# Second mixture of experts: from all 17 experts on every token to tiles of tokens sorted by expert

**Profiler page.** The page is one execution under the profiler, slowest core; times in us unless marked ns, Lnnn a source line. Parts: engine busy times, 40 slices in busy tenths (PEclk is TensorE's granted clock), DMA queues, the critical chain, the costliest instruction groups (busy, mean ns, idle before and its releaser), DMA issues.

```text
span 1700.1 us, 30323 instructions
## 1 busy us (share of the span) xinstructions
PE 1358.8 (80%) x9380; PEld 1110.5 (65%) x9380; DVE 1087.6 (64%) x3984; ACT 844.9 (50%) x1857; POOL 511.8 (30%) x476
## 2 busy tenths in 40 slices
PE   3998699998379994566845889888888988888898
PEld 2454345554279994344634888877788887778887
DVE  2466467766535443576435777777787777778766
ACT  1988588888056662111123445445444544544443
POOL 0001533223435553000025232333233233323320
PEclk8999799999689997688855999999899999989999
DMA  2885211000257772123500000000000000000000
GB/s 85 232 242 170 106 39 39 30 19 17 59 175 242 236 222 80 63 94 115 182 19 15 10 19 18 13 18 5 18 18 18 18 13 18 5 18 18 4 5 9
DMA packets 75018, 115.91 MB, mean 68 GB/s; under 512 B 9524, under 2 KB 61414, under 8 KB 74540
## 3 DMA queue, kind: packets, MB, share of 16 engines
q1 hardware_dynamic: 67492, 102.50, 19.5%
q0 software_dynamic: 7168, 11.75, 2.0%
q10 hardware_dynamic: 264, 0.50, 0.1%
HBM read 68.32 MB, written 46.36 MB: 67 GB/s over the span
## 4 chain that ended last, share of the span: by engine, by line
issue 31%; POOL 9%; PE 5%; DVE 3%; ACT 2%; POOLq 0%; DVEq 0%; ACTq 0%
POOL crs L1223 2%; PE bank L1366 2%; POOL acc L1260 1%; PE bank L1374 1%; POOL x L1246 1%; POOL h_all L1248 1%; POOL x L1230 1%; POOL x L1228 1%; POOL h_all L1238 1%; DVE cst L187 1%; DVE h_all L1672 1%; PE bank L1329 0%; DVE cmv L191 0%; DVE xn L1541 0%; PE bank L1338 0%
## 5 line engine op out<-in xcount | busy, mean ns | idle before, releaser
L703 ACT ACTIVATE arena<-hk,hq 128x325 f32<-128x325 f32 x656 | 302.3, 552 | 0.0
L1374 PE MATMUL bank<-wdn,hid 128*128 128x128 f32 x1632 | 244.9, 289 | 23.1 <-DVE h_all L1672 23.1
L1374 PEld LDWEIGHTS bank<-wdn,hid 128*128 128x128 f32 x1632 | 225.8, 203 | 33.2 <-DVE h_all L1672 21.2
L1460 ACT ACTIVATE gate<-bank 128x325 f32<-128x325 f32 x272 | 118.2, 440 | 241.1 <-PE bank L1366 239.9
L1366 PE MATMUL bank<-x_hi,wgu_hi 128*128 128x326 f32 x544 | 204.0, 375 | 30.6 <-DVE hid L1659 29.7
L1659 DVE TENSOR_TENSOR hid<-gate,bank 128x325 f32<-128x325 f32 x272 | 133.6, 492 | 135.1 <-ACT gate L1460 115.6
L1366 PE MATMUL bank<-x_lo,wgu_hi 128*128 128x326 f32 x544 | 176.5, 324 | 0.0
L1366 PE MATMUL bank<-x_hi,wgu_lo 128*128 128x326 f32 x544 | 176.0, 324 | 0.0
L1672 DVE SCALAR_TENSOR_TENSOR h_all<-bank,combm,h_all 128x128 f32 (+1 forms) x576 | 165.2, 342 | 3.7 <-PE bank L1374 3.5
L528 PE MATMUL bank<-arena,wa 128*32 128x325 f32 x1312 | 148.3, 455 | 0.0
L1263 POOL TENSOR_TENSOR grs<-gve,neghalf 128x24 f32<-128x24 f32 x16 | 71.2, 4447 | 236.7 <-DVE gve L1565 236.7
(11 more groups left out here) (269 smaller groups left out, 2855.1 us busy)
## 6 DMA issues: line engine op xcount, KB each, us to landing
arena<-in_w SPq DMA_DIRECT2D x48, 578.0 KB, 3.9
xs_d<-arena SPq DMA_DIRECT2D x21, 1040.0 KB, 13.6
patch<-in_patches SPq DMA_DIRECT2D x16, 454.0 KB
arena<-xs_d SPq DMA_DIRECT2D x48, 130.0 KB
arena<-y_d SPq DMA_DIRECT2D x16, 207.0 KB
o_d<-arena SPq DMA_DIRECT2D x16, 204.0 KB
o_in<-o_d SPq DMA_DIRECT2D x16, 204.0 KB, 2.5
src_d<-arena SPq DMA_DIRECT2D x16, 192.0 KB
```

The costliest lines, as they stand in the source:

```text
L703: last = nc.scalar.activation(th[:, (NQUAD * b + q) % NQ, n - first, :], hk[:, b % 2, :], ACT.Tanh, bias=hq[:, b % 2, GROUPS[n]:GROUPS[n] ...
L1374: last = nc.tensor.matmul(z_ps[e % 2][:, c * D:(c + 1) * D], hid1[:, e % 3, c * P:(c + 1) * P], wdn[:, e, :], start=True, stop=True)
L1460: nc.scalar.activation(gate[:, e % 2, :], gu_ps[2 * (e % 2)][:, 0:S], ACT.Silu).then_inc(gate_ok.sem, 1)
```

**Old kernel.**

| | value |
|---|---|
| profiled execution, its own time | 1701.97 us |
| its span | 1700.1 us |
| first mixture's tiles (48) | about 486 to 661 us |
| decay products of layer 1 | 830.49 to 854 us |
| warm-up without experts | to 932.7 us |
| stretch 950 to 1500 us: PE / DVE / ACT / POOL busy | 87% / 77% / 47% / 33% |
| granted TensorE clock in it | 0.93 |
| granted TensorE clock 880 to 900, 900 to 950 us | 0.67, 0.65 |
| busiest engine over the span | PE, 1358.8 us (80%) |
| DMA, mean over the span | 68 GB/s |

**Reference program.**

```python
# layer 1, after the retention o (8 heads of 16) of src
o = silu(g) * group_norm(o); x = ln(src + o @ wo.T + bo)
h = ln(gelu(x @ fc1_w.T + fc1_b)) @ fc2_w.T + fc2_b       # 128 -> 512 -> 128
x = h_residual + ln(x + h)                                # then the mixture on xn = normalised x
aff = sigmoid(xn @ gate_w.T)                              # 16 affinities
top3 = top_k(aff + expert_bias, 3); w = aff[top3] / sum(aff[top3])
out = x + swiglu(xn, shared) + sum(w[k] * swiglu(xn, expert[top3[k]]) for k in range(3))
# swiglu: 128 -> 2*128, silu(gate) * up, 128 -> 128
```

**Modification.** The layer 1 block becomes three passes, all unrolled over the images.

1. A pass of B + 5 = 21 steps. A step holds the group norm of image s, the projection and first layer norm of s-1, the feed-forward and second norm of s-2, the third norm, router and shared expert of s-3, the choice of experts and the places of the rows of s-4, and nine indirect DMAs that scatter the rows of s-5 into `xs1_d`, sorted by expert.
2. 76 tiles of 256 sorted rows, each with the weights of its expert in fp32, loaded by an index; each tile's results go by two indirect DMAs to `y1_d`, at the place of their token and choice.
3. A pass over the images that reads the three results of each token, weighs and adds them, and stores the output.

The small weights of layer 1 come in one packed array `wl`, loaded in attention step 4. `xs1_d` (16 experts times 5376 rows of 131 numbers) is filled with a marker in attention steps 5 and later, 42 DMAs. Buffers of attention now lie in `v_all`.

```diff
+K1 = 3; NS1 = NC * K1; XW1 = D + 3; CAP1 = -(-B * S // TM) * TM
+NT1 = (K1 * B * S - E1) // TM + E1
@@ sync, attention
+                        elif b >= 5 and chunk1 < NZ1:
+                            sp.dma_start(fill1[:, chunk1, :]..., unused1[:]...).then_inc(zeroed1.sem, 16)
+                    if b == 4:
+                        sp.dma_start(wl.tile[:], t["wl"]).then_inc(w_late.sem, 16)
@@ gpsimd, pass 1 and the tiles
+                for s in range(B + LAG):
+                    f1, f2, g, sc = s - 1, s - 2, s - 3, s - 5
+                    scatter(sc, 0, 2)
+                    root(g, hve, hrs, hvar_ok, hrstd_ok)
+                    scatter(sc, 2, 4)
+                    root(f1, ave, ars, avar_ok, arstd_ok)
+                    scatter(sc, 4, 6)
+                    root(f2, fve, frs, lvar_ok, lrstd_ok)
+                    scatter(sc, 6, NS1)
+                    root(f2, cve, crs, cvar_ok, crstd_ok)
+                    residual(f2)
+                for i in range(NT1):
+                    need(pool, goal1_ok, i, 1)
+                    need(pool, y1_ok, i, 1, waited)
+                    for j in range(2):
...
+                        pool.indirect_dma_start(y1_d, at, y_t[:, i % NYS, j * D:(j + 1) * D], None).then_inc(y1_saved[i % NYS].sem, 16)
@@ tensor: place, pass 1, a tile
+                        nc.tensor.matmul(banks[7][:, 0:NS1 * E1], tri[:], m, start=True, stop=False, skip_group_check=True)
+                        for j in range(1, NS1):
+                            nc.tensor.matmul(banks[7][:, j * E1:NS1 * E1], ones[:], m[:, 0:(NS1 - j) * E1], start=False, stop=False, skip_group_check=True)
+                        nc.tensor.matmul(banks[7][:, 0:NS1 * E1], ones[:], seen[:, b % 2]..., start=False, stop=True,
...
+                for s in range(B + LAG):
+                    f1, f2, g, tk = s - 1, s - 2, s - 3, s - 4
+                    widen(f2, 0)
+                    widen(f2, 1)
+                    turn_out(f1)
+                    widen(f2, 2)
+                    widen(f2, 3)
+                    project(f1)
+                    turn_rows(g)
+                    place(tk)
+                    route(g)
+                    shared_up(g)
+                    narrow(f2)
+                    turn_hat(f1)
+                    turn_back(f1)
+                    shared_down(g)
...
+                    for k in range(2):
+                        last = nc.tensor.matmul(banks[2 + i % 2][:, k * TM:(k + 1) * TM], w_t[:, i % NW1, k * F1:(k + 1) * F1], xT_t[:, i % 2, :], start=True, stop=True)
...
+                    for j in range(2):
+                        last = nc.tensor.matmul(banks[4 + i % 2][:, j * D:(j + 1) * D], h_t[:, i % 2, j * P:(j + 1) * P], w_t[:, i % NW1, 2 * F1:], start=True, stop=True)
@@ scalar, pass 1 (order of a step)
+                    gelu(f2, 0)
+                    gelu(f2, 1)
+                    copy(f1, oT[:], banks[0][:, 0:SP], oT_full, oT_ok)
+                    gelu(f2, 2)
+                    gelu(f2, 3)
+                    normalise(g, [xr[:, g % NX, c, 0:D] for c in range(NC)], ..., hrs, hnm, hnm_ok, xr_ok)
+                    gelu_squares(f2)
+                    copy(g, xT[:], banks[4][:, 0:SP], xT_full, xT_ok)
+                    normalise(f1, [x_pre[:, c, :] for c in range(NC)], ..., ars, anm, anm_ok, xhat_ok)
+                    copy(g, aff[:, g % 2]..., banks[4][:, SP:SP + NC * E1], rt_full, aff_ok, ACT.Sigmoid)
+                    copy(g, gate[:, 0:S], banks[5][:, 0:S], gu_full, silu_ok, ACT.Silu)
+                    gates(z)
+                    turned_hat(f1)
+                    copy(f1, x1c[:]..., banks[0][:, 0:SP], back_full, x1c_ok)
+                    copy(z, sq[:], og[:, z % 2], centred, sq_ok, ACT.Square)
+                    normalise(f2, [x2[:, c, :] for c in range(NC)], ..., crs, cnm, cnm_ok, x2_ok)
+                    copy(z, gsd[:], gve[:], gve_ok, gsd_ok, ACT.Sqrt)
@@ vector, pass 1 (order of a step) and pass 3
+                    gated(f1)
+                    choose(tk)
+                    residual_stats(g)
+                    weigh(tk)
+                    shift(g, means[2], hrs, hnm, hrstd_ok, hnm_ok)
+                    add_source(f1)
+                    positions(tk)
+                    centre(z)
+                    shift(f1, means[0], ars, anm, arstd_ok, anm_ok)
+                    wide_stats(f2)
+                    shared_hidden(g)
+                    mix_in(f2)
+                    spread(z)
+                    add_shared(g)
+                    shift(f2, means[1], crs, cnm, crstd_ok, cnm_ok)
...
+                for b in range(B):
+                    dve.wait_ge(yg1_here[b % NYG].sem, 32 * (b // NYG + 1))
+                    for k in range(K1):
+                        for c in range(NC):
+                            last = nc.vector.scalar_tensor_tensor(h1(b, c), yg1[:, b % NYG, k, c * D:(c + 1) * D], w_all[:, b, c, k:k + 1], h1(b, c), ALU.mult, ALU.add)
```

More of the change, by code:

```diff
@@ L63 @@
 NOWHERE = 2 * B * P * NC
-BY_ACT = (3, 5, 7, 9)
+K1 = 3
+NS1 = NC * K1
+XW1 = D + 3
+CAP1 = -(-B * S // TM) * TM
+NT1 = (K1 * B * S - E1) // TM + E1
+NJ1 = CAP1 // TM
+NOWHERE1 = B * P * NC * K1
 class Signal:
@@ new lines, in program, with after @@
+            NYG = 4
+            yg1 = sb1("yg1", [P, NYG, K1, SP])
+            def after(old, total, per=1):
+                return Signal(old.sem, per, old.start + total)
+            head_full, head_free = after(f_full, 6 * B, NC), after(f_free, 6 * B, NC)
+            parts_here = [signal(f"parts_here{j}", 48) for j in range(NI)]
+            c_order = signal("c_order")
+            centred, sq_ok, gve_ok, gsd_ok, sg_ok, og_ok = (after(fvar_ok, B), after(frstd_ok, B), after(xf_ok, B), after(hbias_ok, B), after(nmax_ok, B), after(exp_ok, B))
@@ new lines, in program @@
+            seen_ok, place_full, place_read, slot_ok = (signal(n) for n in ("seen_ok", "place_full", "place_read", "slot_ok"))
+            put1 = [after(s, 16 * K0 * len(range(j, B, 4)), 16 * NS1) for j, s in enumerate(scattered)]
+            cnt1_full, tables1_ok = signal("cnt1_full"), signal("tables1_ok")
+            w1_here = [after(s, 32 * len(range(j, B, NY)), 16) for j, s in enumerate(yg_here)] + [after(w_here[4], 16 * len(range(4, NT0, NW)), 16)]
+            x1_here = [after(s, 16 * len(range(j % NR, B, NR)), 16) for j, s in enumerate((*src_put, *g_put[0:2]))]
@@ new lines, in program @@
+            xt1_full, xt1_ok, up1_full, silu1_ok = after(xt_full, NT0), after(xhi_done, NT0), after(up_full, 2 * NT0), after(whi_done, NT0)
+            hid1_ok, y1_full, y1_ok, goal1_ok = after(wlo_done, NT0), after(y_full, NT0), after(y_ok, NT0), after(goal_ok, NT0)
+            y1_saved = [after(s, 32 * len(range(j, NT0, NYS)), 32) for j, s in enumerate(y_saved)]
+            yg1_here = [signal(f"yg1_here{j}", 32) for j in range(NYG)]
+            cleared, summed, out_ok = signal("cleared"), signal("summed"), signal("out_ok", 32)
@@ new lines, in tokens @@
+                def tokens(i):
+                    r = sp.value_load(xidx1[0:1, i:i + 1], min_val=0, max_val=E1 * CAP1 // 2)
+                    sp.dma_start(x_t[:, i % NW1].rearrange("p j n -> p (j n)"), xs1_pairs[bass.ds(r, P), :]).then_inc(x1_here[i % NW1].sem, 16)
+                sp.wait_ge(tables1_ok.sem, 1)
+                for i in range(NW1):
+                    weights(i)
+                for j, s in enumerate(put1):
+                    sp.wait_ge(s.sem, s.at(len(range(j, B, NX)), 0))
@@ new lines, in _, with results @@
+                for i in range(NW1):
+                    tokens(i)
+                for i in range(NT1 - NW1):
+                    need(sp, goal1_ok, i, 1)
+                    need(sp, xt1_full, i, 1)
+                    tokens(i + NW1)
+                    need(sp, y1_full, i, 1)
+                    weights(i + NW1)
+                y_rows = y1_d[0:NOWHERE1, :].rearrange("(b p k c) d -> b p k (c d)", b=B, k=K1, c=NC)
+                def results(b):
+                    if b >= NYG:
+                        sp.wait_ge(summed.sem, b - NYG + 1)
+                    sp.dma_start(yg1[0:LAST, b % NYG], y_rows[b, 0:LAST]).then_inc(yg1_here[b % NYG].sem, 16)
+                    sp.dma_start(yg1[LAST:P, b % NYG, :, 0:2 * D], y_rows[b, LAST:P, :, 0:2 * D]).then_inc(yg1_here[b % NYG].sem, 16)
@@ new lines, in _ @@
+                sp.wait_ge(cleared.sem, 1)
+                for j, s in enumerate(y1_saved):
+                    sp.wait_ge(s.sem, s.at(len(range(j, NT1, NYS)), 0))
+                for b in range(NYG):
+                    results(b)
+                for b in range(B):
+                    sp.wait_ge(summed.sem, summed.at(b, 1))
+                    if b + NYG < B:
+                        results(b + NYG)
+                    h3 = h_all[:, b * SP:(b + 1) * SP].rearrange("p (c d) -> p c d", c=NC)
+                    sp.dma_start(out[b, 0:2 * P, :].rearrange("(c p) d -> p c d", p=P), h3[:, 0:2, :]).then_inc(out_ok.sem, 16)
```

(150 more changed lines are left out.)

914 lines of the change are left out of this document (386 added, 528 removed).

**Effect.** Change in run time: +15.8%.

The changed kernel takes 1985.19 us (median of 4 runs, 1983.01 to 1990.52) against 1716.05 us (1712.12 to 1717.27) for the kernel before on the same chip: ratio 1.158, 95% interval 1.155 to 1.161. It lies far above the predicted range of 1650 to 1800 us.

A forecast was written before the change was run, and what follows sets the result against it. After the change the first pass's dependency chain was to decide, no engine being full: start 862, pass 580, change 13, tiles 196, drain and loads 12, additions and store 56, together 1719; with profiling offset 1735 us, range 1650 to 1800.

The forecast's parts named there:

- the sum of 1719 us for the span: Whole profiled span: start, first pass, change to the tiles, tiles, drain and loads, additions and last store; 1719 against 1700 us.
- the start of layer 1's steps: Where attention and the first mixture are over and the first pass begins: put at 862 us.
- The marker's 42 DMAs lie in attention steps and cost little: Marker fills in attention: claimed to cost little, with no time of their own in the sum.
- The first pass: Layer 1's first pass: no engine full, fixed orders chain five images; 34 us a full step, about 580 us.
- the clock may fall: First pass: the clock may fall with TensorE under two thirds busy; no size given.
- The tiles: 76 tiles: two GpSimd indirect DMAs each, 1.26 us apart, at least 192 us; TensorE, about 1.8 us a tile, hides.
- The end: After the tiles: drain and loads 12 us, additions and last store 56 us.
- The 53 us for the additions alone: Last pass: nine weighed additions per image at 346 ns, 16 images, about 53 us.
- The strongest way to the other side: First pass: chain overlaps more, a step takes 29 us, pass about 500 us, kernel 1655 us; faster had chance 0.41.

**Why the prediction was wrong.**

**Main cause.** The prediction, 1735 us with slower as the likelier side, was off by 250 us because it priced two groups of DMAs at almost nothing. First, the last pass reads each image's results in loads of 69 and 59 rows, and took 12.2 us an image for 2.7 us of additions. With the same bytes in loads of 128, 64 and 5 rows an image took 2.7 us, and the pass, from first to last addition, 43.8 us instead of 185.2; with the 59 rows alone cut into 48 and 11 an image took 5.2 us. Both fit loads that are dealt to as many of the 16 DMA engines as divide their rows, 3 for 69 rows and 1 for 59, so that one engine carries 307 KB an image (138 KB after the small cut); that one engine is full is worked out from this, not seen in a view. Second, 42 marker fills of 1048 KB stand ahead of the patch loads in one queue, and attention waits for its patches: 102 us of TensorE in the profile beyond the very first load, against 4 us in the kernel before. With the patch loads on another queue the first mixture started 55 us earlier, and with four fills an image instead of six 61 us earlier, against 555 us in the same call. The two edits to the loads together (even loads in the last pass, patch loads on ScalarE's queue) brought the kernel from 1957.85 to 1753.37 us, with 1708.68 us for the kernel before beside them. In the profile the sum of 1719 us for the span was exceeded by 262 us: 120 at the start of layer 1's steps, 137 at the end, 6 in between.

**The start of layer 1's steps, put at 862 us, where it was in the kernel before.** It was 981.8. "The marker's 42 DMAs lie in attention steps and cost little" is the first step that failed: 107 us of the 120 lie there (86 us and about 70 us on the two other chips, against the one trace of before). The fills are 45 million bytes; at the 182 GB/s at which they went, six of them and a patch load need 41 us, while an image of attention takes 24. The profile before held the hint. Its own fills of nearly the same size went in the same queue as the patches, and five of them stood there for 17.7 and 23.5 us, all but the time of an image:

```profile
74.45 17.72 SPq L346 DMA_DIRECT2D xs_d<-arena  x5
92.21 3.57 SPq L326 DMA_DIRECT2D patch<-in_patches  x1
95.83 2.81 SPq L346 DMA_DIRECT2D xs_d<-arena  x1
101.95 23.50 SPq L346 DMA_DIRECT2D xs_d<-arena  x5
```

Six of 3.5 to 4.7 us and a patch load of 3.6 would have been 25 to 32 us.

**The first pass, put at 580 us (34 us a full step).** It took 584, its full steps 34.2 us. The parts were less good than the sum, so luck may have its share. The waits in the trace have the predicted shape: VectorE waits for the square root at the start of a step, for the places, and for the narrowing, one after the other.

```profile
1308.42 0.31 DVE L1750 TENSOR_TENSOR spot<-bank,wl 128x144 f32<-128x144 f32 x1 [4.09 <-PE bank L1428]
1318.81 0.16 DVE L1668 TENSOR_SCALAR fmean<-bank 128x3 f32<-128x3 f32 x1 [6.74 <-PE bank L1385]
1328.92 0.30 DVE L1642 RECIPROCAL grs<-gsd 128x24 f32<-128x24 f32 x1 [2.86 <-ACT gsd L1488]
```

But VectorE had 16 us of work in a step (183.36 of 400 us), not 21, and TensorE 28 us (324.37 of 400), not 21. The prediction had said that the clock may fall, and put no price on it: the granted clock was 0.62 of 2.4 GHz, mostly the lower of its two levels (1.2 GHz), where the steps of the kernel before had 0.93. The same feed-forward matmuls took 350 and 711 ns on average instead of 274 and 486. Whether the two errors offset each other in the 34 us, and which share of a step the clock costs, was not tried.

**The tiles, put at 196 us, bound by two indirect DMAs of GpSimd.** Right: 195.5 us for 76 tiles, 2.57 us each, and the timeline of the changed kernel shows 1.27 us between two of them, as at the first mixture's end (1.26):

```profile
1599.68 0.96 POOL L1306 DMA_INDIRECT y_d<-y_t,goal_u  x1 [0.31 <-issue]
1600.95 0.97 POOL L1306 DMA_INDIRECT y_d<-y_t,goal_u  x1 [0.30 <-DVE goal_u L1803]
1602.22 0.97 POOL L1306 DMA_INDIRECT y_d<-y_t,goal_u  x1 [0.30 <-issue]
```

**The end, put at 68 us (drain and loads 12, additions and last store 56).** It was 204.7. This is the second step that failed, and the larger one: additions at 346 ns were right (348), but the loads were given almost no time beside them, and were 12.2 us an image. (The 53 us for the additions alone was high too: 144 at 346 ns are 50 us, and they were busy for 42.1, as they start every 0.29 to 0.30 us.) With the even loads the same stretch took 54 us. The kernel before reads its first mixture's results in loads of the same 69 and 59 rows (207 and 118 KB), in steps of 9.3 to 9.8 us in which no compute engine is full (from 680 to 760 us VectorE, the busiest, is busy for 51 of 80 us), and its queue already stood for over 6 us at a store; that was to be seen:

```profile
739.10 0.34 SPq L383 DMA_DIRECT2D arena<-y_d  x1
739.48 1.02 SPq L384 DMA_DIRECT2D arena<-y_d  x1
740.54 6.27 SPq L393 DMA_DIRECT2D src_d<-arena  x1
```

**The strongest way to the other side** was a step of 29 us. It did not come about, and neither did any gain: even with both groups of DMAs mended the kernel took 1.022 of the time before, where the predicted 1735 us stand at 1.010 of the 1717.11 us they began from. The prediction held slower for the likelier side, and rightly, but for the length of the first pass, which came out as it was put; most of what made the kernel 16% slower was not in its sum, so the right side is in good part luck.

**What to carry to other kernels.**

Price a DMA by the busiest engine and by its queue, not by its bytes alone: the times of the loads with 69 and 59 leading rows fit 3 engines and 1, the largest divisors up to 16, and a cut into 128, 64 and 5 rows took three issues of 0.5 to 0.7 us an image instead of two and gave 140 us. Work moved into "idle" DMA time goes in behind or ahead of something; before bulk fills are put into a queue, compare one round of them (here 35 us) with the round of compute that waits for the load behind them (24 us), and spread them or give the small load a queue of its own. Spreading gave 61 us here. The second queue gave 53 to 55 us, and with it other fills, for which attention waits as well, landed later. A low DMA share beside a wait for DMA was the sign of uneven dealing here.

**What the runs showed of the hardware that was not expected.**

- DMA share is a mean over 16 engines and can hide one that sets the pace: 0.15 at 12.2 us an image, 0.35 at 5.2 us, 0.79 at 2.7 us, for the same bytes.
- With uneven loads the issuing queue itself stops: SyncE stood 9.5 us (median) at a store of 128 KB, and 0.43 us at the same store with even loads.
- The DMA engines are shared, but the order in a queue matters: at a DMA share of up to 0.91 the patch loads came in time from a second queue. The Trainium skill, page "DMA: Bandwidth & Descriptors", section "Issuing engines are not separate DMA queues", says that issuing from several engines saves only the time on the sequencer. For bandwidth the trace agrees: from 250 to 450 us the DMA engines moved 196 GB/s with the patch loads on the second queue, and 190 in the two kernels of the same call that kept the order. Here the time on the sequencer was 35 us of fills ahead of the load.
- The granted clock did not follow PE's busy share: 0.62 from 1100 to 1500 us of the first pass with PE busy for 81% of it, 0.96 in the tiles (1600 to 1780 us) with 67%.
